# Attention with denominators through DRAM, spread epilogues and a second exponential

**Profiler page.** How to read it: one execution, slowest core, us unless ns; L and a number is a source line. 1 busy time by engine, 2 the same in 40 slices (tenths; PEclk the granted TensorE clock), 3 DMA queues, 4 the chain that set the end, 5 groups by cost and what they waited for, 6 DMA issues and landing times.

```text
span 1892.0 us, 21910 instructions; the slowest of 8 cores (1873.1 to 1892.0 us)
## 1 busy us (share of the span) xinstructions
PE 1612.2 (85%) x6550; PEld 1228.9 (65%) x6556; DVE 1280.7 (68%) x2069; ACT 820.6 (43%) x964; POOL 61.1 (3%) x100
## 2 busy tenths in 40 slices
PE   5786888877887787775799999998887999999995
PEld 2454555654565564454588888887665888888874
DVE  0455787888888889755466677666756666676646
ACT  1444877777768768622133222332232332223320
POOL 1000000010000000001100000000021000000000
PEclk9888999999999999887899999999998999999997
DMA  8221121015001003127723232233288232232202
GB/s 250 68 67 67 45 87 48 1 46 56 1 27 63 1 1 112 58 81 204 161 82 98 84 93 72 84 101 113 93 240 151 83 101 88 82 81 86 77 23 89
DMA packets 68161, 159.01 MB, mean 84 GB/s; under 512 B 8272, under 2 KB 24656, under 8 KB 67792
## 3 DMA queue, kind: packets, MB, share of 16 engines
q1 hardware_dynamic: 57168, 119.84, 22.4%
q0 software_dynamic: 10880, 37.77, 7.5%
HBM read 140.80 MB, written 16.79 MB: 83 GB/s over the span
## 4 chain that ended last, share of the span: by engine, by line
PE 57%; DVE 15%; issue 10%; DMA 9%; ACT 6%; POOL 1%; DVEq 0%; SPq 0%; ACTq 0%; POOLq 0%
PE S L530 21%; PE P L551 11%; PE P L553 11%; DVE EV L700 5%; DMA ACC<-b2r 3%; DMA ACC<-z1d 3%; DVE DT L706 3%; ACT EU L966 3%; PE P L443 2%; PE P L445 2%; PE P L456 1%; ACT ET L1043 1%; PE S L425 1%; PE S L329 1%; DMA WQ<-wq 1%
## 5 line engine op out<-in xcount | busy, mean ns | idle before, releaser
L530 PE MATMUL S<-ZM,W1M 128*128 128x512 f32 x2048 | 476.1, 394 | 24.2 <-DVE W1M L609 12.8
L530 PEld LDWEIGHTS S<-ZM,W1M 128*128 128x128 f32 x2048 | 389.7, 191 | 108.2 <-issue 26.5
L551 PE MATMUL P<-W2M,HM 128*128 128x512 f32 x1024 | 409.5, 400 | 46.4 <-DVE HM L606 28.1
L553 PE MATMUL P<-W2M,HM 128*128 128x512 f32 x1024 | 406.6, 397 | 0.0
L700 DVE TENSOR_TENSOR EV<-ET,EU 128x1024 fp32r<-128x1024 f32 x256 | 309.9, 1217 | 88.7 <-ACT EU L966 77.3
L1043 ACT ACTIVATE ET<-S,nbias 128x1024 f32<-128x1024 f32 x256 | 282.5, 1114 | 89.7 <-PE S L425 79.2
L443 PE MATMUL P<-EU,KVT 128*128 128x512 f32 x512 | 221.1, 432 | 105.6 <-DVE EV L700 103.3
L551 PEld LDWEIGHTS P<-W2M,HM 128*128 128x128 f32 x1024 | 197.5, 193 | 93.4 <-issue 52.3
L966 ACT ACTIVATE W2M<-W2R 128x512 fp32r<-128x512 f32 x128 | 75.0, 626 | 382.7 <-PE P L553 335.8
L823 DVE TENSOR_TENSOR ACC<-P,ACC 128x512 f32<-128x512 f32 x256 | 173.5, 687 | 90.4 <-PE P L553 65.1
L553 PEld LDWEIGHTS P<-W2M,HM 128*128 128x128 f32 x1024 | 197.6, 193 | 41.0
(11 more groups left out here) (108 smaller groups left out, 1285.9 us busy)
## 6 DMA issues: line engine op xcount, KB each, us to landing
W1R<-w SPq DMA_DIRECT2D x64, 512.0 KB, 3.5
W2R<-w SPq DMA_DIRECT2D x128, 256.0 KB, 3.6
WQ<-wq SPq DMA_DIRECT2D x16, 512.0 KB, 11.6
XR<-xT SPq DMA_DIRECT2D x16, 512.0 KB, 5.5
WO<-wo SPq DMA_DIRECT2D x16, 512.0 KB, 7.2
XT<-xtok SPq DMA_DIRECT2D x16, 512.0 KB, 6.2
z1d<-XT POOLq DMA_DIRECT2D x16, 512.0 KB, 3.4
E<-evd SPq DMA_DIRECT2D x64, 128.0 KB, 3.4
```

The source lines that it names most:

```text
L530: mm = e.matmul(ps[:, half * 512:(half + 1) * 512], W1M[m % 2][:, k, c, :], ZM[:, half, c, k, :], start=(c == 0 and k == 0), stop=(c == DC ...
L551: e.matmul(ps[:], HM[:, hs, 0, t * 128:(t + 1) * 128], W2M[tau % 2][:, k, 0, :], start=(k == 0), stop=False)
L553: mm = e.matmul(ps[:], HM[:, hs, 1, t * 128:(t + 1) * 128], W2M[tau % 2][:, k, 1, :], start=False, stop=(k == 3))
```

**Timings so far.**

| what | value |
|---|---|
| median of 3 executions | 1901.77 us (1898.25 to 2029.12) |
| the profiled execution | 1893.61 us, span 1892.0 us |
| scores of the first and last unit start at | 181.1 and 787.8 us |
| DVE, rounded copy of one unit (128x1024) | 0.68 us |
| DVE, one of the two products for U32 (64x512) | 0.688 us |
| ACT, copy of one head's denominators (64x512) | 0.594 us |
| granted TensorE clock, 240 to 740 us | 0.95 to 0.98 |

**Computes.**

```python
def attn(x, Wq, Wkv_down, Wk_up, Wv_up, Wo):
    q = (x @ Wq.T).reshape(b, t, 8, 256)
    kv = x @ Wkv_down.T                       # 64 per token
    k = (kv @ Wk_up.T).reshape(b, t, 8, 256)
    v = (kv @ Wv_up.T).reshape(b, t, 8, 256)
    p = softmax(einsum('bqhd,bkhd->bhqk', q, k) / 16)
    return einsum('bhqk,bkhd->bqhd', p, v).reshape(b, t, 2048) @ Wo.T

x = layernorm(x + attn(x, ...))
x = layernorm(x + ffn(x, W1, b1, W2, b2, scale))   # 1024 -> 4096 -> 1024, exact gelu
```

**Patch.** It has four parts. The reciprocals: instead of 64 rows per head, ACT copies one row of denominators per head; the two rows of a pair go to DRAM, come back as a tile RC of 128 x 8, DVE takes the reciprocal of that, and it goes to DRAM again and back, spread over 64 partitions per head, into DT. The epilogue's steps lie in later and separate units. The rounded copies that ACT makes come from a second exponential of the scores in PSUM, with log(63/64) added to the bias, directly behind the first; the scores of unit n + 2 wait for it. Which units ACT copies alternates, three of four in units 10 to 35 of the later query blocks (148 of 256 units on ACT, before 160). The interleaved work moves by a few units to match, and the SP program puts the new transfers between its loads.

```diff
 def u_on_act(n):
-    return n % 8 in (0, 2, 3, 5, 6)
+    if n >= 64 and 10 <= n % 64 < 36:
+        return n % 4 != 3
+    return n % 2 == 0
...
+    dnd = nc.dram_tensor("dnd", [2, 2, 512], F32, kind="Internal").ap()
+    rcd = nc.dram_tensor("rcd", [2, 2, 512], F32, kind="Internal").ap()
...
+        def den_in(P):
+            for h in range(2):
+                e.wait_ge(a_den, 2 * P + h + 1)
+                r = 64 if h == 0 else 0
+                e.dma_start(out=dnd[P % 2, h:h + 1, :], in_=DT[r:r + 1, :]).then_inc(s_dn, 16)
+            e.wait_ge(s_dn, 32 * (P + 1))
+            src = dnd[P % 2, 0:1, 0:1]
+            e.dma_start(out=RC[:], in_=bass.AP(tensor=src.tensor, offset=src.offset,
+                                               ap=[[8, 128], [1, 8]])).then_inc(s_di, 16)
+
+        def den_out(P):
+            e.wait_ge(v_rc, P + 1)
+            dst = rcd[P % 2, 0:1, 0:1]
+            e.dma_start(out=bass.AP(tensor=dst.tensor, offset=dst.offset, ap=[[8, 128], [1, 8]]),
+                        in_=RC[:]).then_inc(s_ro, 16)
+            e.wait_ge(s_ro, 16 * (P + 1))
+            ge(e, v_u32, 2 * P)
+            for h in range(2):
+                src = rcd[P % 2, h:h + 1, :]
+                e.dma_start(out=DT[h * 64:h * 64 + 64, :],
+                            in_=bass.AP(tensor=src.tensor, offset=src.offset,
+                                        ap=[[0, 64], [1, 512]])).then_inc(s_ri, 16)
...
+        load_wo(0)
+        load_wo(1)
+        den_trip(0)
+        load_wo(2)
+        den_trip(1)
+        load_wo(3)
+        den_trip(2)
...
+        for P in range(10, 14):
+            den_trip(P)
+        e.wait_ge(s_zst, 192)
+        for t in range(6):
+            load_zs0(t)
+        den_trip(14)
+        load_zs0(6)
+        load_zs0(7)
         load_w1(1)
+        den_in(15)
         load_w2(0)
+        den_out(15)
...
         # TensorE, scores(n)
             ge(e, a_exp, n - 1)
+            if n >= 2 and u_on_act(n - 2):
+                e.wait_ge(a_eu, N_ACT_U[n - 2])
...
             if kk == 0 and hi >= 3:
-                e.wait_ge(v_u32, 2 * ((hi - 3) // 2 + 1))
+                e.wait_ge(v_u32, hi - 2)
...
-            if 1 <= qi <= 3 and 8 <= u <= 22 and u % 2 == 0:
-                y_half(qi - 1, (u - 8) // 2)
+            if 1 <= qi <= 3 and 12 <= u <= 26 and u % 2 == 0:
+                y_half(qi - 1, (u - 12) // 2)
...
         # DVE
-        def recip(P, k):
-            if k == 0:
-                e.wait_ge(a_den, 2 * P + 2)
-            cs = slice(k * 128, (k + 1) * 128)
-            e.reciprocal(DT[:, cs], DT[:, cs]).then_inc(v_rc)
+        def recip(P):
+            e.wait_ge(s_di, 16 * (P + 1))
+            e.reciprocal(RC[:], RC[:]).then_inc(v_rc)
...
         def epilogue(P, k):
-            if 2 <= k <= 5:
-                recip(P, k - 2)
-            if k == 5:
-                u32(P)
-            if k == (8 if P % 4 == 0 else 6):
+            if k == 4:
+                recip(P)
+            if k == 7:
+                u32(P, 0)
+            if k == 8:
+                u32(P, 1)
+            if k == (13 if P % 4 == 0 else 10):
                 uq(P)
...
         # ACT
         def eu(n):
-            e.wait_ge(a_exp, n + 1)
+            qi, h = n // 64, (n // 8) % 8
             ge(e, pe_pv, n - 2)
-            scaled(EU[:, n % 3, :], ET[:, n % 4, :], (AL - 1.0) / AL).then_inc(a_eu)
+            e.activation(out=EU[:, n % 3, :], in_=S[n % 2][:], func=AF.Exp,
+                         bias=nbiu[:, 8 * qi + h:8 * qi + h + 1], scale=1.0).then_inc(a_eu)
 
         def den(P, h):
             ge(e, v_u32, 2 * P)
             e.wait_ge(pe_pv, 16 * P + 8 * (h + 1))
-            src = hd(2 * P + h)[64:128, :] if h == 0 else hd(2 * P + h)[0:64, :]
-            scaled(DT[h * 64:h * 64 + 64, :], src, 1.0).then_inc(a_den)
+            r = 64 if h == 0 else 0
+            scaled(DT[r:r + 1, :], hd(2 * P + h)[r:r + 1, :], 1.0).then_inc(a_den)
...
         exp(0)
+        eu(0)
         for n in range(NU):
             qi, u = divmod(n, 64)
             if n + 1 < NU:
                 exp(n + 1)
-            if u_on_act(n):
-                eu(n)
+                if u_on_act(n + 1):
+                    eu(n + 1)
```

More of the change, by code:

```diff
@@ L1 @@
+import math
 import numpy as np
@@ L30, in ge @@
         e.wait_ge(sem, v)
+BT_U = {10: 0, 12: 1, 22: 2, 24: 3, 36: 4, 38: 5, 50: 6, 52: 7}
 def u_on_act(n):
-    return n % 8 in (0, 2, 3, 5, 6)
+    if n >= 64 and 10 <= n % 64 < 36:
+        return n % 4 != 3
+    return n % 2 == 0
 N_ACT_U = [sum(u_on_act(i) for i in range(n + 1)) for n in range(NU)]
@@ L86, in build_nc @@
     nbias = at("nbias", [128, 32], F32, 3168)
+    nbiu = at("nbiu", [128, 32], F32, 3360)
     QS = at("QS", [128, NQB, H, QBS], F32R, 3584)
@@ L117, in build_nc @@
     WVU = at("WVU", [128, 16, 128], F32, 200192)
+    RC = at("RC", [128, 8], F32, 3328)
     HM = at("HM", [128, HS, 2, 1024], F32R, 69120)
@@ L146, in build_nc @@
     s_acc = sem("s_acc")
+    s_dn, s_di, s_ro, s_ri = sem("s_dn"), sem("s_di"), sem("s_ro"), sem("s_ri")
     s_b2 = [sem(f"s_b2_{i}") for i in range(8)]
@@ L221, in sync_program, with load_wo @@
         e.dma_start(out=WVU[:], in_=wvu).then_inc(s_wvu, 16)
-        for p in range(4):
+        def load_wo(p):
             if p == 0:
@@ L228, in sync_program, with den_trip @@
                 e.dma_start(out=WO[:, j, :], in_=wo[p, :, j, :]).then_inc(s_wo, 16)
+        def den_in(P):
[19 more added lines that the diff above has]
+                                        ap=[[0, 64], [1, 512]])).then_inc(s_ri, 16)
+        def den_trip(P):
+            den_in(P)
+            den_out(P)
         def load_xt(qi):
@@ L233, in load_xt @@
                 e.dma_start(out=XT[:, t, :], in_=xtok[r:r + 128, :]).then_inc(s_xt, 16)
[L235 to L239, removed]
         def load_w1(m):
@@ L279, in load_e2, with load_zs0 @@
                                         ap=[[0, 128], [1, 256]])).then_inc(s_e2[tau % 2], 16)
[L281 to L285, removed]
+        def load_zs0(t):
             if t >= 4:
@@ L288, in sync_program @@
             e.dma_start(out=ZS0[:, t % 4, :], in_=z1d[t * 128:(t + 1) * 128, :]).then_inc(s_zs0[(t // 2) % 2], 16)
+        load_wo(0)
[5 more added lines that the diff above has]
+        den_trip(2)
+        e.wait_ge(pe_bt, 8)
+        load_xt(0)
+        for P in range(3, 6):
+            den_trip(P)
+        e.wait_ge(s_zst, 64)
+        e.wait_ge(pe_z1, 1)
+        load_xt(1)
+        load_w1(0)
+        for P in range(6, 10):
+            den_trip(P)
+        e.wait_ge(s_zst, 128)
+        load_xt(2)
+        for P in range(10, 14):
+            den_trip(P)
+        e.wait_ge(s_zst, 192)
[4 more added lines that the diff above has]
+        load_zs0(7)
         load_w1(1)
+        den_in(15)
         load_w2(0)
+        den_out(15)
         e.wait_ge(pe_zb, 16)
@@ L564, in tensor_program @@
                 weighted(n - 1)
-            if qi == 0 and u >= 10 and (u - 10) % 12 in (0, 2) and u < 50:
-                bt_half((u - 10) // 12, ((u - 10) % 12) // 2)
-            if 1 <= qi <= 3 and 8 <= u <= 22 and u % 2 == 0:
-                y_half(qi - 1, (u - 8) // 2)
-            if qi == 1 and u == 32:
+            if qi == 0 and u in BT_U:
+                bt_half(BT_U[u] // 2, BT_U[u] % 2)
+            if 1 <= qi <= 3 and 12 <= u <= 26 and u % 2 == 0:
+                y_half(qi - 1, (u - 12) // 2)
+            if qi == 1 and u == 36:
                 z1_cols()
-            if qi == 3 and 36 <= u <= 58 and u % 2 == 0:
-                zb(0, (u - 36) // 2)
+            if qi == 3 and 40 <= u <= 62 and u % 2 == 0:
+                zb(0, (u - 40) // 2)
         for j in range(12, 16):
@@ L689, in vector_program @@
         e.tensor_scalar(nbias[:], nbias[:], U_CLAMP, -1.0, op0=ALU.min, op1=ALU.mult).then_inc(v_nb)
+        e.wait_ge(v_nb, 3)
+        e.tensor_scalar_add(nbiu[:], nbias[:], math.log((AL - 1.0) / AL)).then_inc(v_nb)
         def unit(n):
             x = ET[:, n % 4, :]
+            e.wait_ge(a_exp, n + 1)
             if not u_on_act(n):
-                e.wait_ge(a_exp, n + 1)
                 ge(e, pe_pv, n - 2)
@@ L700, in unit, with u32 @@
             e.tensor_sub(EV[:, n % 4, :], x, f(EU[:, n % 3, :])).then_inc(v_ev)
-        def recip(P, k):
-            if k == 0:
-                e.wait_ge(a_den, 2 * P + 2)
-            cs = slice(k * 128, (k + 1) * 128)
-            e.reciprocal(DT[:, cs], DT[:, cs]).then_inc(v_rc)
[L708 to L714, removed]
+        def recip(P):
+            e.wait_ge(s_di, 16 * (P + 1))
+            e.reciprocal(RC[:], RC[:]).then_inc(v_rc)
+        def u32(P, h):
+            if h == 0:
+                e.wait_ge(s_ri, 32 * (P + 1))
+                ge(e, a_ua, P)
+                ge(e, v_uq, P)
+            ps = slice(h * 64, h * 64 + 64)
+            e.tensor_mul(U32[ps, :], hd(2 * P + h)[ps, :], DT[ps, :]).then_inc(v_u32)
         def uq(P):
@@ L837, in norm2 @@
```

(36 more changed lines are left out.)

**After the run.** New time over old: 0.967, so faster.

The changed kernel takes 1836.23 us (median; 1831.37 the lowest) against 1901.77 us: 0.967 of the time before, with a 95% interval of 0.964 to 0.970. The profiled execution took 1831.37 us with a span of 1829.8 us. The gain lies in the attention stage, and the rest of the kernel gave a little back. A few executions of every kernel, before and after, are some per cent longer while the cores of one die show a lower granted clock (1971 us here), and the ratios leave them out.

What follows compares the result with a forecast made beforehand. It took DVE and ACT together, with stalls where DVE is held up, to set the attention stage. The stage falls 62 us to about 545, the end adds 5 us; forecast 1843 us, range 1808 to 1890.

Steps and rivals of the forecast that it cites:

- DVE's saved work turned into time by a fixed busy share: Attention stage: DVE's work falls from about 534 to 484 us; at 85 to 90% busy the stage takes 62 us less.
- the reciprocals' 60 us: Attention stage, DVE: 64 reciprocals of 0.946 us removed, 60 us of the fuller engine's work.
- busy share of 85 to 90%: Attention stage: DVE and ACT, with some 1.9 us of work per unit, stay as busy as now; about 545 us.
- the earlier copies: Attention stage: ACT's rounded copy comes one ACT slot sooner for DVE; no size given.
- 5 us more at the end: End of attention: the last trip of denominators stands behind weight loads and costs 5 us.
- 1 us for each of 16 pairs: Attention stage: DVE's wait for each pair's denominator transfers, 1 us on average, counted within the 545 us.
- The feared case: Transfers of over 3 us behind 2 MB loads hold DVE 6 us in each of 16 pairs, near 96 us; about 1920 us.

**Why the time was forecast rightly, and the reason only in part.**

**The main cause.** ACT's rounded copy now comes directly behind the exponential of its own unit; before, it stood behind the exponential of the next one. That one step, put alone into the kernel before, shortened attention (from the first scores to the last) from 606 to 568 us and the whole kernel to 0.978 of its time (0.970 to 0.986). Taken out of the changed kernel, it lengthened attention from 536 to 579 us. DVE's differences had waited 77 us for these copies; they wait 21 us with this step alone, and 4 us in the changed kernel, where the units that ACT copies alternate too. DVE's differences then reach TensorE sooner (TensorE's wait for them fell from 103 to 42 us by this step alone), and TensorE's scores reach ACT sooner (79 to 37 us). It is mostly the place and not PSUM as the source: with copies of the first exponential's result in the new place attention took 543 us.

**The step that failed: DVE's saved work turned into time by a fixed busy share.** The forecast took the reciprocals' 60 us off DVE's work, divided what is left by a busy share of 85 to 90% that was to stay as it was, and so had attention 62 us shorter. To the earlier copies, which it names, it gave no number. In the runs the busy share moves: 83% before, 88% with the earlier copies alone and DVE's work unchanged (38 us won), 80% with all the rest of the change and the copies late (27 us won), and 94%, 506 of 540 us, with the reciprocals put back on DVE in the changed kernel. There attention took 539 us against 536, and the whole kernel 1835 us against 1836. So the change gained next to nothing from the reciprocals: what DVE no longer worked, it stood waiting for their transfers.

**What was right in size, and luck.** Attention was forecast at about 545 us and took 540 us on the profiled core. The terms under it were off: DVE's work was put at 534 us before and 484 after, where the traces have 504 and 461 us over attention, and the busy share before is 504 of 607 us, 83%. The forecast's 484 us at 85 to 90% give 538 to 569 us, so 545 lies near the low end, and its parts add up to 1845 us and not 1843. That the sum came out near the measurement is luck in part: what was counted for the reciprocals stood in for what the earlier copies gave.

Forecast, too, were 5 us more at the end for the last trip (the way of a pair's denominators through DRAM and back). From the last scores to the end it is 1104 us before and 1109 us after on the profiled cores (1892.0 - 787.8 and 1829.8 - 721.0), 1096 and 1101 us by the median of the eight. The timeline shows where DVE stands in the last trip:

```profile
740.45 0.20 DVE L769 RECIPROCAL RC<-RC 128x8 f32<-128x8 f32 x1 [2.62 <-DMA RC<-dnd]
...
750.87 1.41 DVE L777 TENSOR_TENSOR U<-P,DT 64x512 f32<-64x512 f32 x2 [8.11 <-DMA DT<-rcd]
```

But the cores of that one execution lie between 1091 and 1109 us, and with no trips at all the median was 1098 us: that the last trip made the 5 us is not shown.

**The transfers cost more than allowed, for another reason than feared.** Allowed was 1 us for each of 16 pairs. DVE stood 20 us for the denominators coming in and 27 us for the reciprocals coming back, the end included; 29 us of that in two waits of 12 and 17 us. The feared case, transfers of over 3 us behind 2 MB loads in every pair, did not come: three of the four steps land in 1.7, 1.5 and 2.9 us by the median. What held two trips was a gather of 16 KB by single elements on another queue, which took 30 us to land. Read as consecutive elements, it landed in 6 us, and attention fell from 536 to 510 us. Loads of 2.5 MB stood before one of the two held trips in both kernels, and without the slow gather they cost DVE no such wait. So the way through DRAM would be worth about 29 us (539 with the reciprocals on DVE, 510 with the trips and the quick gather), and the gather takes 26 of them. This is an estimate: the quick gather was not run with the reciprocals on DVE, where DVE waited for no transfer during the gather.

The Trainium skill, page "DMA: Bandwidth & Descriptors", section "Issuing engines are not separate DMA queues", says that transfers run on the same 16 DMA engines whichever engine started them, and interleave there. The trace fits that: SP's 2 KB store took 19.7 us (from 427 us on) while the gather that GpSimd had issued was under way (its packets run to 444 us).

**What carries the rest.** Of the 70 us that attention lost, 38 are the second exponential by itself. The alternation of the copies was worth 12 us, measured in the changed kernel by going back to the old choice (548 against 536 us). The reciprocals through DRAM were worth 3 us net, if anything. Some 17 us are left over for the later places of the epilogue and for how the parts work together; the epilogue was not run by itself, and since parts overlap, this remainder is an estimate and not a measurement.

**What to carry to other kernels.**

Where three engines hand each other work in a ring, look first for an instruction that stands in front of one that another engine waits for; moving the awaited one forward can be worth more than taking work off the busiest engine. Busy time that has gone is not time gained, and the busy share is no constant to divide by: put the work back alone and see whether the time returns. Before small transfers are put on a path that an engine waits for, look for element-wise transfers in the same stretch, whatever queue they are on.

**What the hardware did that was not expected.**

The gather of 16 KB by single elements took 29.8 us to land on the profiled core, and 6.1 us with as many consecutive elements; while it ran, another queue's transfers of 2 KB and 128 KB took 19.7 and 14.8 us. And DVE held 94% busy over 540 us while it exchanged work with two other engines, where 83% in a quiet stretch of the kernel before had looked like a limit.
